# One gather in forty taken off the Pool: rows fetched one by one by SyncE at addresses held in registers

## The edit

Two groups of four steps, 54 and 94 (steps 216 to 219 and 376 to 379), are no longer gathered by the Pool. In each of the 43 first blocks of eight steps SyncE, behind the store of the block, takes the next six runs: for each it loads four row numbers from `chain_src` into registers, and issues four transfers of one row (1 KB) from `hp_d` to a scratch in DRAM, `rg_d`. That is 24 transfers in a block and 1024 in all. Two blocks before a group is used, SyncE waits for its 512 rows and loads them into the group's buffer in the ring with one transfer of 512 KB. Two semaphores of before are made one, `cnt_em_taken`, with the same order of work.

```diff
+    RQ, RP = (54, 94), 6
...
+    rg_d = nc.dram_tensor("rg_d", [len(RQ) * P, GJ * D], fp32, kind="Internal").ap()
...
+                def fetch_rows(n, p):
+                    j = RQ[n] * GJ
+                    regs = [eng.alloc_register(name=f"row{n}_{p}_{k}") for k in range(GJ)]
+                    eng.load(regs, chain_src[p:p + 1, j:j + GJ])
+                    for k, r in enumerate(regs):
+                        at = eng.snap(r, donate=True, min_val=0, max_val=N - 1)
+                        eng.dma_start(rg_d[n * P + p:n * P + p + 1, k * D:(k + 1) * D],
+                                      hp_d[bass.ds(at, 1), :]).then_inc(rows_apart, 16)
+
+                def place_rows(n):
+                    q = RQ[n]
+                    eng.wait_ge(rows_apart, 16 * (n + 1) * P * GJ)
+                    eng.wait_ge(gw_ready, (GQ[GQ.index(q) - RINGG] + 1) * GJ)
+                    eng.dma_start(gath[slot_of(q)][:, :], rg_d[n * P:(n + 1) * P, :]).then_inc(rows_placed, 16)
+
+                row_no = count()
                 for q in range(NHJ):
                     for j0, j1 in stores(q):
                         eng.wait_ge(stepped, j1)
                         eng.dma_start(hist_d[0:P * CH, :].rearrange("(p j) f -> p (j f)", p=P)[:, j0 * D:j1 * D],
                                       hist[q % RINGH][:, (j0 - q * HJ) * D:(j1 - q * HJ) * D]).then_inc(saved[q % RINGH], 16)
+                    if q + 1 in [r * GJ // HJ - 2 for r in RQ]:
+                        place_rows([r * GJ // HJ - 2 for r in RQ].index(q + 1))
+                    for _ in range(min(RP, len(RQ) * P - q * RP)):
+                        fetch_rows(*divmod(next(row_no), P))
...
                 for n, q in enumerate(GQ):
+                    if q in RQ:
+                        continue
                     if n >= RINGG:
                         eng.wait_ge(gw_ready, (GQ[n - RINGG] + 1) * GJ)
...
                     elif j % GJ == 0:
-                        eng.wait_ge(got[slot_of(q)], (GQ.index(q) // RINGG) * (16 * GJ) + 16 * min(GJ, CH - q * GJ))
+                        if q in RQ:
+                            eng.wait_ge(rows_placed, 16 * (RQ.index(q) + 1))
+                        else:
+                            before = [p for p in GQ if p < q and p not in RQ and slot_of(p) == slot_of(q)]
+                            eng.wait_ge(got[slot_of(q)], 16 * GJ * len(before) + 16 * min(GJ, CH - q * GJ))
```

More of the change, by code:

```diff
@@ L53, in gnn_two_layers @@
     assert XQ[-1] < NGJ - 1 and GJ * D == 1024
+    RQ, RP = (54, 94), 6
+    assert not set(RQ) & set(XQ) and all(q * GJ % HJ == 0 for q in RQ)
     hist_d = nc.dram_tensor("hist_d", [P * CH + 1 + P, D], fp32, kind="Internal").ap()
@@ L580, in gnn_two_layers @@
             hot_used = sem2("hot_used")
-            cnt_taken = sem2("cnt_taken")
+            cnt_em_taken = sem2("cnt_em_taken")
             ends_in = sem2("ends_in")
@@ L600, in gnn_two_layers @@
             xr_load = sem2("xr_load")
+            rows_apart = sem2("rows_apart")
+            rows_placed = sem2("rows_placed")
             eh_ready = sem2("eh_ready")
@@ L632, in gnn_two_layers @@
             w0_ready = sem2("w0_ready")
-            em_taken = sem2("em_taken")
             T_TASK, T_EMB, T_VW, T_MC = range(1, 5)
@@ L786, in _ @@
                 eng.wait_ge(tps, 5)
-                eng.wait_ge(em_taken, 1)
+                eng.wait_ge(cnt_em_taken, 2)
                 for i in range(TG):
@@ L995, in _ @@
                         count_ends(q)
-                eng.wait_ge(cnt_taken, 1)
+                eng.wait_ge(cnt_em_taken, 1)
                 eng.matmul(bank(0)[0:WIN, 0:NT], tri[:, :], cnt_n[:, :], start=True, stop=True)
@@ L1177, in weights @@
                         eng.wait_ge(tps, 5)
-                        eng.tensor_copy(em[:, :], bank(7)[0:TY, 0:D]).then_inc(em_taken, 1)
+                        eng.tensor_copy(em[:, :], bank(7)[0:TY, 0:D]).then_inc(cnt_em_taken, 1)
                 def tie():
@@ L1194, in ends @@
                         eng.wait_ge(hot_used, NBJ)
-                        eng.tensor_copy(cnt_n[:, :], bank(2)[0:WIN, 0:NT]).then_inc(cnt_taken, 1)
+                        eng.tensor_copy(cnt_n[:, :], bank(2)[0:WIN, 0:NT]).then_inc(cnt_em_taken, 1)
                     if part == 1:
```

## What the kernel has to compute

```python
h = jnp.maximum(_layernorm(x, axis=-1), 0.0)
# _L0_gnn_ref:
h = jax.nn.relu(feat @ W_pool.T + b_pool)          # hp, 3125 x 256
m = h[src] * weight                                # 50000 rows of 256
neigh = jax.ops.segment_max(m, dst, num_segments=n)
...
return feat @ W_self.T + b_self + (neigh @ W_neigh.T + b_neigh)
# _L1_gnn_ref: attention over the same edges, then a segment sum
```

## The kernel as it stood

| | |
|---|---|
| time, median of 3 | 1243.22 us (1242.94 to 1244.71) |
| profiled execution, its time | 1240.79 us |
| profiled execution, its span | 1238.7 us |
| busy: PE, VectorE, ScalarE, Pool | 1047.0, 915.3, 643.4, 829.6 us |
| DMA over the span | 272.00 MB, mean 220 GB/s |
| Pool busy from 200 to 300, 300 to 400 and 400 to 500 us | 75.62, 75.63, 74.68 us |
| VectorE busy in the same stretches | 64.96, 69.30, 57.86 us |
| share of the DMA engines in the same stretches | 0.77, 0.72, 0.68 |

### Profiler output for the unedited kernel

The page is one execution under the profiler, slowest core; times in us unless marked ns, Lnnn a source line. Parts: engine busy times, 40 slices in busy tenths (PEclk is TensorE's granted clock), DMA queues, the critical chain, the costliest instruction groups (busy, mean ns, idle before and its releaser), DMA issues. The chain is left out here.

```text
span 1238.7 us, 19342 instructions
## 1 busy us (share of the span) xinstructions
PE 1047.0 (85%) x5241; PEld 789.6 (64%) x5241; DVE 915.3 (74%) x2702; ACT 643.4 (52%) x1547; POOL 829.6 (67%) x868
## 2 busy tenths in 40 slices
PE   6538889889649750789989999999999999999994
PEld 5424455546428420678767777777777777777783
DVE  6668686558766754457678888888888888888768
ACT  5434545435654544233356666666666666666564
POOL 5777777777777777552477777777777777777112
PEclk9865555555555555899999999999999999999998
DMA  9968776967766776446567777777777777777242
GB/s 267 294 162 280 262 253 222 355 238 243 266 212 226 253 241 211 149 149 164 157 200 220 232 239 233 233 232 231 231 234 232 236 232 232 232 233 232 83 101 82
DMA packets 103082, 272.00 MB, mean 220 GB/s; under 512 B 21351, under 2 KB 42375, under 8 KB 96836
## 3 DMA queue, kind: packets, MB, share of 16 engines
q0 software_dynamic: 53856, 164.87, 44.1%
q1 hardware_dynamic: 47332, 104.15, 25.2%
q10 hardware_dynamic: 1792, 1.75, 0.6%
HBM read 197.12 MB, written 72.44 MB: 218 GB/s over the span
## 5 line engine op out<-in xcount | busy, mean ns | idle before, releaser
L1524 POOL DMA_INDIRECT gbuf<-pm_d,srcs x350 | 335.5, 959 | 121.4 <-issue 102.5
L777 POOL DMA_INDIRECT gath<-hp_d,chain_src x351 | 332.2, 947 | 107.1 <-issue 98.3
L1050 DVE SCALAR_TENSOR_TENSOR hist<-hist,smask,ps 128x256 f32<-128x256 f32 x390 | 186.9, 479 | 143.0 <-ACT ps L821 128.5
L821 ACT ACTIVATE ps<-gath,chain_w 128x256 f32<-128x256 f32 x351 | 150.7, 466 | 202.6 <-DMA gath<-hp_d,chain_src 133.9
L1751 ACT ACTIVATE ps<-ps 128x512 f32<-128x512 f32 x210 | 122.1, 582 | 192.1 <-PE ps L1659 192.1
L1659 PE MATMUL ps<-gbuf,ident 128*128 128x256 f32 x700 | 210.0, 382 | 0.0
L1657 PE MATMUL ps<-qw,halves 128*128 x1254 | 206.2, 274 | 4.1 <-DVE qw L1857 4.1
L1920 DVE TENSOR_TENSOR acc<-ps,acc 112x272 f32 x418 | 182.3, 436 | 14.0 <-PE ps L1681 10.3
L1681 PE MATMUL ps<-gbuf,placed 128*112 128x272 f32 x700 | 174.7, 393 | 1.2 <-ACT placed L1770 1.2
L1657 PEld LDWEIGHTS ps<-qw,halves 128*128 128x128 bf16 x1254 | 123.1, 98 | 73.8 <-issue 5.3
L1941 DVE CUSTOM_DVE_ANT_0 gbuf<-ps,w2b 128x256 f32<-128x256 f32 x350 | 133.8, 420 | 46.7 <-ACT ps L1751 46.7
(11 more groups left out here) (303 smaller groups left out, 1633.3 us busy)
## 6 DMA issues: line engine op xcount, KB each, us to landing
hist_d<-hist SPq DMA_DIRECT2D x48, 1024.0 KB, 4.8
wn<-node_row_d SPq DMA_DIRECT2D x26, 224.0 KB, 3.5
key<-node_row_d SPq DMA_DIRECT2D x26, 224.0 KB, 3.5
gath<-hp_d,chain_src POOLq DMA_INDIRECT x351, 3.6
gbuf<-pm_d,srcs POOLq DMA_INDIRECT x350, 3.8
xg_d<-xs SPq DMA_DIRECT2D x8, 512.0 KB
xr<-xg_d SPq DMA_DIRECT2D x8, 512.0 KB, 6.3
hb_d<-gbuf SPq DMA_DIRECT2D x7, 448.0 KB, 3.3
```

The costliest lines, as they stand in the source:

```text
L777: eng.indirect_dma_start(row_at(j), None, hp_d[:, :], bass.IndirectOffsetOnAxis(ap=chain_src[:, j:j + 1], axis=0)).then_inc(got[slot_of(q) ...
L821: eng.activation(weighted_at(j), row_at(j), ACT.Copy, scale=chain_w[:, j:j + 1]).then_inc(gw_ready, 1)
L1050: eng.scalar_tensor_tensor(out=state_at(j), in0=state_at(j - 1) if j else first_state[:, :], scalar=smask[:, j:j + 1], in1=weighted_at(j), ...
L1524: eng.indirect_dma_start(gath3(g % RING)[:, k, 0:2 * D], None, pm_d[:, :], bass.IndirectOffsetOnAxis(ap=srcs[:, g * SG + k:g * SG + k + 1] ...
```

## Forecast, written ahead of the run

The prediction took the chain as Pool-paced until SyncE's blocks, about 10.5 us against 9.0, set the pace: +65 us, about 20 us given back, sum +45 us less some overlap, about 1282 us, range 1232 to 1345 us.

## Measured

Slower: a run takes 38.0% more time than it did.

The changed kernel takes 1715.51 us (median of 3, 1714.38 to 1717.27) against 1243.22 us: 1.380 times as long, 95% interval 1.377 to 1.383. It is slower by 472 us, far outside the range that was forecast. The profiled execution's span is 1713.5 us.

The account below looks back on a forecast made before the run.

Parts of the forecast that it names:

- given back: Chain behind the last fetch: the Pool's filled ring of 24 steps and a faster run-out return about 20 us.
- The Pool sets the pace, and eight gathers are worth 10 us: Chain: 351 Pool gathers pace it, about 9.0 us per eight steps; removing eight gathers takes off 10 us of Pool time.
- SyncE has about 8.0 us free in a block, and if it overruns, the two buffers of hist bind VectorE to it: Chain blocks: SyncE waits 377.0 us over some 47 blocks, about 8.0 us each; hist's two buffers hold VectorE to its pace.
- An issue of one row takes 0.28 to 0.32 us from start to start; an address adds 0.06 us, so 0.37 us a row: SyncE's row fetches: 24 issues take 7.4 us a block; each address calculation was estimated at 0.06 us.
- A load of four registers takes 0.2 us: SyncE's six loads a block: estimated at 0.2 us each, 2.6 us together with 24 address calculations.
- A block of SyncE then lasts about 10.5 us: SyncE's 43 fetching blocks: about 10.5 us each against 9.0, costing 43 x 1.5 = +65 us.
- The range, 1232 to 1345 us: Whole kernel: 1282 us predicted within 1232 to 1345 us; chances faster 0.37, within 0.2% 0.05, slower 0.58.
- The other side: SyncE's fetches: loads and addresses nearly free, block under 9.4 us, Pool's 10 us come off whole, 1234 us; faster had 0.37.

## Review

### Why the prediction was wrong

**The main cause.** SyncE works in order, and the row fetches stand between one store of hist and the next. A block of its work (one store of eight steps and the 24 fetches behind it) takes 20.4 us where the Pool gave the chain eight steps in 8.77 us. VectorE may not reuse a buffer of hist before its store has landed, so the whole chain runs at SyncE's pace for 43 blocks; VectorE's wait for these stores rose from 4.4 to 446.3 us. The price of a block accounts for the loss of every kernel with fetches that was run. Each row below takes the first and last start of the row transfers from its trace, subtracts 42.6 blocks of 8.77 us (373.6 us), and compares with the loss measured:

| kernel | fetches run for | over 373.6 us | loss measured | given back |
|---|---|---|---|---|
| the change | 867.2 us | 493.6 | 472.3 | 21 |
| constant addresses, no loads | 735.3 us | 361.7 | 343.2 | 19 |
| rows straight into SBUF, one piece | 658.9 us | 285.3 | 264.1 | 21 |
| rows into SBUF, 16 pieces | 691.1 us | 317.5 | 297.0 | 20 |
| DRAM to DRAM, one piece | 1044.7 us | 671.1 | 648.6 | 23 |
| one group, three runs a block | 476.9 us | 103.3 | 85.8 | 18 |

What is over is lost, but for a nearly constant 18 to 23 us. The table shows that nothing outside the fetching stretch adds to the loss; that SyncE sets the pace within it is shown by the waits, as SyncE waited for VectorE only seven times, 32.3 us in all, against 377.0 us before. With half the fetches the loss was 86 us and not half of 472 us, so it is not a price for each transfer.

Point by point:

- *The Pool sets the pace, and eight gathers are worth 10 us.* Right. With the fetches left out and the two buffers filled by one plain transfer each, the kernel took 1232.22 us against 1240.72 us, 8.5 us less, and 10 us lie within the interval.
- *SyncE has about 8.0 us free in a block, and if it overruns, the two buffers of hist bind VectorE to it.* Right; its wait of 377.0 us fell to 32.3 us. The mechanism of the loss was foreseen, and its direction with it; its size was not.
- *About 20 us are given back, as the Pool fills its ring meanwhile and the chain runs out faster behind the last fetch.* The size and the faster run-out are right: from the 44th store of hist to the last took 44.4 us before the change and takes 24.3 us now. That it comes from the ring is not shown. With a ring of four buffers in place of six and the rows straight into SBUF the same stretch took 23.2 us, which speaks against the depth of the ring as its cause.
- *An issue of one row takes 0.28 to 0.32 us from start to start; an address adds 0.06 us, so 0.37 us a row.* This is the step that failed. A row took 0.675 us, 0.492 us of it the issue and 0.18 us the register work and gaps ahead of it, and 24 rows are 7.3 us a block more than forecast. The rows that the price was read from were issues between DRAM and SBUF. The fetch has both ends in DRAM, and with the row numbers replaced by constants and the loads left out the issue was no shorter: 0.589 us, 1583.89 us for the kernel. With the same registers but SBUF as the destination it was 0.228 us in one piece and 0.316 us in 16 pieces, and the kernel took 1504.82 and 1541.09 us. At 16 pieces the rows into SBUF came 0.50 us apart: so of the 0.31 us missing in a row some 0.18 us are the second end in DRAM, and some 0.13 us are register work priced at 0.06 us an address.
- *A load of four registers takes 0.2 us.* Mis-sized, and read from no row: 0.305 us, with its gap about 0.33, six times a block, 0.8 us more than forecast.
- *A block of SyncE then lasts about 10.5 us.* The terms give more: 10.0 us of new work against 8.0 us free is an overrun of 2.0 us and a block of 11.0 us, so +86 us and not +65 us, and about 1309 us in place of 1282 us. That slip is small beside the 9.3 us by which 20.4 us exceed 11.0 us.
- The rest of those 9.3 us, about 1.2 us, stood in no term. Most of it is one issue: in 39 of the 43 blocks the second row behind the 1 MB store took over 0.74 us to issue, 1.20 us in the mean of all blocks, against 0.492 us for the others. The store's own issue grew from 0.320 to 0.572 us.
- *The range, 1232 to 1345 us.* It let a block be at most about 12 us, and so trusted a price from another form of transfer. As the loss grows by 43 times the overrun, each 0.1 us on a row is worth 43 x 24 x 0.1 = 103 us; a range that leaves 63 us above and 50 us below needed the row priced to about half of that.
- *The other side: the loads and addresses are nearly free, the block stays under 9.4 us, and 1234 us come out.* The block was twice that long.

What stays open: why an issue with both ends in DRAM is longer. The Trainium skill (DMA: Bandwidth & Descriptors, section "Anatomy of one DMA — SWDGE (gpsimd) path") puts the sequencer's dispatch at about 50 ns for the Pool's path; SyncE's issues here took 228 to 589 ns, and for this queue the measured number decides.

### What to carry to other kernels

Price work that is added to a sequencer by an issue of the same form: both ends, the cut into pieces, and what stands right ahead of it and behind it. Multiply it by the count in one period and compare with the queue's free time in that period. And where an in-order queue also carries the store that frees a buffer of the critical chain, whatever stands ahead of that store is on the critical path as soon as the period is full: half the fetches cost 86 us here, all of them 472 us.

### What the runs showed of the hardware

- SyncE's issue of 1 KB at an address from a register: 228 ns to SBUF in one piece, 316 ns to SBUF in 16 pieces, 492 ns DRAM to DRAM in 16 pieces, 560 ns in one.
- An issue can weigh on those behind it. The issue of a 1 MB store took 0.320 us in the kernel before and 0.572 us in the changed one, and the second row behind it took about 1.2 us in place of 0.492 us; with rows into SBUF in one piece that second row took 0.91 us in place of 0.228 us (medians).
- Back to back at constant addresses an issue from DRAM to DRAM lasted 589 ns; with 0.18 us of register work between issues it lasted 492 ns, and the rows came 0.632 and 0.675 us apart. That fits a part of the issue that goes on beside the register work; no run isolates it.
- A load of four registers from SBUF took 0.30 us behind transfers in 16 pieces, and 0.56 us (to SBUF) and 0.81 us (DRAM to DRAM) behind transfers in one piece.
- TensorE's granted clock was 0.50 (1.2 GHz) in the changed kernel's chain between 400 and 800 us, with TensorE busy for about a third of the time, and also 0.50 in the kernel before between 200 and 300 us, with TensorE busy 84.89 of 100 us. It was 0.94, so mostly 2.4 GHz, in the changed kernel between 1000 and 1060 us, where TensorE was busy 55.30 of 60 us.
